# A mixture of experts regrouped into three stages

## What was changed

`shared_expert` does the norms and logits and, slab by slab, the whole shared expert without its routing weight, kept in `y_shared`; the dynamic weights are turned after its first three slabs. `route` runs the same VectorE chain (left out below), and beside it the 32 gate and up units of the dynamic experts: ScalarE takes silu and also copies up, GpSimd multiplies and keeps all 32 products in SBUF. The two exponentials of the chain are put ahead of ScalarE's units 5 and 25, the two counting products ahead of TensorE's unit 18. Four scratch tiles of the chain lie where the products of the last two slabs will be, so GpSimd waits for `mask_done` ahead of unit 24. `weigh_experts` weights the kept products, does the down products in two banks, weights `y_shared` on ScalarE, and adds both to x on GpSimd. The loops are unrolled, and the memory of `LatentRaw` is taken after `route`.

```diff
...
+def product3(eng, r, bank, hi, lo, s):
+    eng.matmul(bank[:, :], hi, r.h_hi[:, s, :], start=True, stop=False)
+    eng.matmul(bank[:, :], hi, r.h_lo[:, s, :], start=False, stop=False)
+    return eng.matmul(bank[:, :], lo, r.h_hi[:, s, :], start=False, stop=True)
...
+def shared_expert(nc, a, k, r):
...
+                def low(s):
+                    eng.wait_ge(h_kept, s + 1)
+                    eng.tensor_tensor(r.h_lo[:, s, :], hT[:, s % 2, :], r.h_hi[:, s, :].bitcast(F32), ALU.subtract).then_inc(low_done, 1)
...
+                norm.pool_rstd(eng, 1, 1)
+                low(0)
+                for s in range(B):
+                    if s + 2 < B:
+                        norm.pool_rstd(eng, s + 2, s % 2)
+                    if s + 1 < B:
+                        low(s + 1)
...
+                def gate_up(s, u):
+                    n = s * 2 + u - DYN_UNITS
+                    if n >= 2:
+                        eng.wait_ge(silu_done, n - 1)
+                    product3(eng, r, ps_g[u % 2], r.gate_hi[:, u, :], r.gate_lo[:, u, :], s).then_inc(gate_done, 1)
+                    if n >= 2:
+                        eng.wait_ge(product_done, n - 1)
+                    product3(eng, r, ps_u[u % 2], r.up_hi[:, u, :], r.up_lo[:, u, :], s).then_inc(up_done, 1)
+                def down(s, u):
+                    eng.wait_ge(product_done, s * 2 + u - DYN_UNITS + 1)
+                    if u == DYN_UNITS and s > 0:
+                        eng.wait_ge(y_kept, s)
+                    for t in range(T):
+                        last = eng.matmul(ps_y[:, t * P:(t + 1) * P], product[:, u % 2, t * P:(t + 1) * P], r.down[:, u, :],
+                                          start=(u == DYN_UNITS and t == 0), stop=(u == UNITS - 1), skip_group_check=True)
+                    last.then_inc(down_done, 1)
+                def logits(s):
+                    for t in range(T):
+                        at = (s * T + t) * E_ALL
+                        last = eng.matmul(ps_l[:, at:at + E_ALL], hT[:, s % 2, t * P:(t + 1) * P], gateT[:, :], start=True, stop=True)
+                    last.then_inc(logits_done, 1)
...
+                def turn_dyn(i):
+                    n = splits[i][0]
+                    eng.wait_ge(dyn_in, 3 * 16)
+                    if i == 0:
+                        eng.wait_ge(shared_hi, 3)
+                    else:
+                        eng.wait_ge(dyn_hi, i)
+                        eng.wait_ge(dyn_lo, i)
+                    for u in range(DYN_UNITS):
+                        last = eng.transpose(ps_w[:, u * P:(u + 1) * P], raw[n][:, u, :], k.ident[:, :])
+                    last.then_inc(dyn_turned, 1)
...
+                for s in range(B):
                     eng.wait_ge(h_done, s + 1)
...
+                    if s + 1 < B:
+                        norm.tensor_turn(eng, ps_t, s + 1, 1 - s % 2)
+                    eng.wait_ge(h_kept, s + 1)
+                    eng.wait_ge(low_done, s + 1)
+                    gate_up(s, DYN_UNITS)
+                    if s > 0:
+                        down(s - 1, UNITS - 1)
+                    logits(s)
+                    gate_up(s, UNITS - 1)
+                    down(s, DYN_UNITS)
+                    if s < 3:
+                        turn_dyn(s)
+                down(B - 1, UNITS - 1)
             @block.scalar
             def _(eng):
                 eng.wait_ge(g_turned, 1)
                 eng.activation(gateT[:, :], ps_l[:, 0:E_ALL], ACT.Copy).then_inc(g_done, 1)
...
+                def bend(s, u):
+                    n = s * 2 + u - DYN_UNITS
+                    eng.wait_ge(gate_done, n + 1)
+                    if n >= 2:
+                        eng.wait_ge(product_done, n - 1)
+                    eng.activation(silu_g[:, u % 2, :], ps_g[u % 2][:, :], ACT.Silu).then_inc(silu_done, 1)
+                modulate(0)
+                for s in range(B):
+                    if s + 1 < B:
+                        modulate(s + 1)
+                    bend(s, DYN_UNITS)
+                    bend(s, UNITS - 1)
+                    if s < 3:
+                        eng.wait_ge(dyn_turned, s + 1)
+                        eng.activation(flat(splits[s][1][:, 0:DYN_UNITS, :]), ps_w[:, :], ACT.Copy).then_inc(dyn_hi, 1)
...
+                def multiply(s, u):
+                    n = s * 2 + u - DYN_UNITS
+                    eng.wait_ge(silu_done, n + 1)
+                    eng.wait_ge(up_done, n + 1)
+                    if n >= 2:
+                        eng.wait_ge(down_done, n - 1)
+                    eng.tensor_tensor(product[:, u % 2, :], silu_g[:, u % 2, :], ps_u[u % 2][:, :], ALU.mult).then_inc(product_done, 1)
+                def keep(s):
+                    eng.wait_ge(down_done, s * 2 + 2)
+                    eng.tensor_tensor(r.y_shared[:, s, :, :], ps_y[:, :].rearrange("p (t d) -> p t d", t=T),
+                                      k.gates[:, s, 1, :].unsqueeze(1).to_broadcast([P, T, D]), ALU.mult).then_inc(y_kept, 1)
...
+                for s in range(B):
+                    if s + 2 < B:
+                        norm.vector_stats(eng, s + 2, s % 2)
+                    multiply(s, DYN_UNITS)
+                    if s > 0:
+                        keep(s - 1)
+                    if s + 2 < B:
+                        eng.wait_ge(norm.turned, s + 1)
+                        norm.vector_normalise(eng, s + 2, s % 2)
+                    multiply(s, UNITS - 1)
+                    if s < 2:
+                        eng.wait_ge(dyn_hi, s + 1)
+                        low_part(s, ps_w, 0, DYN_UNITS, dyn_lo)
+                    if s == 2:
+                        eng.wait_ge(dyn_hi, 3)
+                        eng.sem_inc(dyn_lo, 1)
+                keep(B - 1)
                 eng.wait_ge(logits_done, B)
...
+FIRST_EXP, COUNTING, SECOND_EXP = 5, 18, 25
+def route(nc, a, k, r):
...
+                for n in range(B * DYN_UNITS):
+                    s, u = divmod(n, DYN_UNITS)
+                    if n == SPARE * DYN_UNITS:
+                        eng.wait_ge(mask_done, 1)
+                    eng.wait_ge(silu_done, n + 1)
+                    eng.wait_ge(up_copied, n + 1)
+                    eng.tensor_tensor(r.product(s, u), silu_g[:, n % 2, :], up_kept[:, n % 2, :], ALU.mult).then_inc(product_done, 1)
+            @block.tensor
+            def _(eng):
+                for n in range(B * DYN_UNITS):
+                    s, u = divmod(n, DYN_UNITS)
+                    if n == COUNTING:
+                        eng.wait_ge(consts_in, 32)
+                        eng.wait_ge(pool_done, 1)
+                        eng.wait_ge(mask_done, 1)
+                        flat = mask[:, :, :].rearrange("p t e -> p (t e)")
+                        eng.matmul(ps_in[:, 0:TILES * E_DYN], causal[:, :], flat, start=True, stop=True)
+                        eng.matmul(ps_all[:, 0:TILES * E_DYN], ones[:, :], flat, start=True, stop=True).then_inc(counted, 1)
+                    if n >= 2:
+                        eng.wait_ge(silu_done, n - 1)
+                    product3(eng, r, ps_g[n % 2], r.gate_hi[:, u, :], r.gate_lo[:, u, :], s).then_inc(gate_done, 1)
+                    if n >= 2:
+                        eng.wait_ge(up_copied, n - 1)
+                    product3(eng, r, ps_u[n % 2], r.up_hi[:, u, :], r.up_lo[:, u, :], s).then_inc(up_done, 1)
+            @block.scalar
+            def _(eng):
+                for n in range(B * DYN_UNITS):
+                    if n == FIRST_EXP:
...
+                                       shifted[:, :, :].rearrange("p t e -> p (t e)"), ACT.Exp).then_inc(expo9_done, 1)
+                    eng.wait_ge(gate_done, n + 1)
+                    if n >= 2:
+                        eng.wait_ge(product_done, n - 1)
+                    eng.activation(silu_g[:, n % 2, :], ps_g[n % 2][:, :], ACT.Silu).then_inc(silu_done, 1)
+                    eng.wait_ge(up_done, n + 1)
+                    eng.activation(up_kept[:, n % 2, :], ps_u[n % 2][:, :], ACT.Copy).then_inc(up_copied, 1)
...
+def weigh_experts(nc, a, k, r, raw):
...
+                def copy_pair(s):
                     for at in (0, 32):
+                        last = eng.tensor_copy(pair[:, s % 2, :, at:at + E_ALL], r.weights[:, s * T:s * T + T, :])
                     last.then_inc(pair_done, 1)
...
+                copy_pair(0)
+                copy_pair(1)
+                raw.pool_setup(eng)
+                for s in range(B):
+                    if s + 2 < B:
+                        eng.wait_ge(turned, s + 1)
+                        copy_pair(s + 2)
+                    xs = k.x[:, s, :, :].rearrange("p t d -> p (t d)")
+                    eng.wait_ge(shared_weighed, s + 1)
+                    eng.tensor_tensor(xs, r.y_shared[:, s, :, :].rearrange("p t d -> p (t d)"), xs, ALU.add).then_inc(shared_added, 1)
+                    eng.wait_ge(shared_added, s + 1)
                     eng.wait_ge(scaled_done, s + 1)
...
```

(223 more changed lines are left out.)

317 lines of the change are left out of this document (138 added, 179 removed).

## The computation

```python
x = hidden_states.reshape(T, Hv)                 # normalised and modulated rows, T = 4096
full_logits = x @ gate_w.T                       # 8 dynamic experts and 1 shared
mult, sel = _sparse_mixer(dyn_logits)            # top 4, each with its own softmax
mult = jnp.where(slot_valid, mult, 0.0)
rw = jnp.zeros((T, E_DYN), x.dtype).at[rows[:, None], sel].add(mult)
rw = rw / jnp.sum(rw, axis=-1, keepdims=True)
mask_dyn = (rw > 0).astype(jnp.int32)
mask_dyn = mask_dyn * (jnp.cumsum(mask_dyn, axis=0) <= cap)      # capacity over all rows
gw = jax.nn.softmax(jnp.where(expert_mask == 0, -jnp.inf, full_logits), axis=-1)
gd = rw * jnp.sum(gw[:, :E_DYN], axis=-1, keepdims=True)
global_w = jnp.concatenate([gd, gw[:, E_DYN:]], axis=-1) * maskf
g = jnp.einsum('th,eih->tei', x, dyn_gate_w)     # inner size 64
u = jnp.einsum('th,eih->tei', x, dyn_up_w)
y_dyn = jnp.einsum('tei,ehi->teh', jax.nn.silu(g) * u, dyn_down_w)
out = jnp.einsum('te,teh->th', global_w[:, :E_DYN], y_dyn)
gs = jnp.einsum('th,fih->tfi', x, sh_gate_w)     # shared expert, inner size 256
us = jnp.einsum('th,fih->tfi', x, sh_up_w)
y_sh = jnp.einsum('tfi,fhi->tfh', jax.nn.silu(gs) * us, sh_down_w)
out = out + jnp.einsum('tf,tfh->th', global_w[:, E_DYN:], y_sh)
```

## Where the time went without the edit

| | |
|---|---|
| median of 3 runs | 1004.82 us (1002.94 to 1005.88) |
| profiled execution, and its span | 1004.75 us, 1002.8 us |
| linear attention ends, `fold_latent` begins | 264 us, 478 us |
| busy over the span: TensorE, VectorE, ScalarE, GpSimd | 81%, 62%, 43%, 42% |
| silu of one unit (ScalarE, 128x512) | 598 ns, 48 of them |
| product, weighting of one unit (VectorE, 128x512) | 682, 686 ns, 48 of each |
| one table load of ScalarE | 1283 ns, 2 from 264 to 480 us |
| reciprocal root of a slab (GpSimd) | 1039 ns, 8 of them |

### One profiled run, no edit

One profiled execution on the slowest core, in us unless ns is written; L12 is line 12 of the kernel. 1 busy time (PEld: TensorE's weight loads), 2 busy tenths in 40 slices (PEclk: granted clock), 3 DMA queues, 4 the chain that ended last, 5 costly groups with the idle time before them and its releaser, 6 DMA issues. The chain is left out here.

```text
span 1002.8 us, 15645 instructions
## 1 busy us (share of the span) xinstructions
PE 816.6 (81%) x4858; PEld 547.6 (55%) x4858; DVE 625.6 (62%) x1439; ACT 432.9 (43%) x772; POOL 416.6 (42%) x429
## 2 busy tenths in 40 slices
PE   3698889998363299999588999999999999884776
PEld 2355556665252178888445555555555556332665
DVE  4266657776447555555356778778777776623564
ACT  0434444442132032222025666657565757541553
POOL 7233323331250100110102957676675848581343
PEclk9989989999655589999558999999999999986799
DMA  6311111111100100000000000000000000000011
GB/s 218 102 32 37 30 35 42 43 43 43 49 0 3 49 12 2 0 0 0 1 0 2 1 2 1 2 2 1 1 0 1 1 1 2 1 1 25 11 32 42
DMA packets 24657, 21.70 MB, mean 22 GB/s; under 512 B 6339, under 2 KB 19378, under 8 KB 24347
## 3 DMA queue, kind: packets, MB, share of 16 engines
q1 hardware_dynamic: 24218, 20.89, 7.7%
q0 software_dynamic: 384, 0.13, 0.1%
HBM read 10.38 MB, written 2.11 MB: 12 GB/s over the span
## 5 line engine op out<-in xcount | busy, mean ns | idle before, releaser
L1751 DVE TENSOR_REDUCE a_top<-a_ps_m 128x1 f32<-128x512 f32 x256 | 166.8, 665 | 61.7 <-PE a_ps_m L1530 60.9
L1669 ACT ACTIVATE a_expo<-a_ps_s 128x512 f32<-128x512 f32 x256 | 149.6, 603 | 77.1 <-PE a_ps_s L1540 71.4
L1481 POOL TENSOR_TENSOR a_expo_sum<-a_expo_sum,a_expo 128x512 f32<-128x512 f32 x112 | 146.6, 1309 | 17.7 <-ACT a_expo L1669 6.6
L1530 PE MATMUL a_ps_m<-a_key_hi,a_q_hi 128*128 128x512 f32 x256 | 110.2, 436 | 12.2 <-DVE a_top L1751 9.1
L646 DVE TENSOR_TENSOR masked<-ps_e,causal 128x512 f32<-128x512 f32 x128 | 86.1, 684 | 50.9 <-PE ps_e L400 50.5
L1539 PE MATMUL a_ps_s<-a_q_both,a_key_hi 128*128 128x512 f32 x256 | 112.1, 438 | 1.2 <-ACT a_expo L1669 0.6
L1540 PE MATMUL a_ps_s<-a_q_hi,a_key_lo 128*128 128x512 f32 x256 | 102.7, 401 | 0.0
L1481 POOL TENSOR_TENSOR a_expo_sum<-a_expo 128x512 f32<-128x512 f32 x56 | 72.1, 1287 | 69.0 <-ACT a_expo L1669 68.9
L1720 DVE RECIPROCAL a_inverse<-a_total 128x64 f32<-128x64 f32 x128 | 66.3, 531 | 23.8 <-ACT a_total L1658 23.8
L400 PE MATMUL ps_e<-q_heads,k_stack 128*128 128x512 f32 x128 | 61.4, 538 | 23.6 <-DMA q_heads<-q_stack 22.2
L1539 PEld LDWEIGHTS a_ps_s<-a_q_both,a_key_hi 128*128 128x128 f32 x256 | 49.0, 192 | 56.4 <-ACT a_expo L1669 39.9
(11 more groups left out here) (318 smaller groups left out, 1668.5 us busy)
## 6 DMA issues: line engine op xcount, KB each, us to landing
q_heads<-q_stack SPq DMA_DIRECT2D x128, 64.0 KB, 2.0
x<-in_L_attn_x_dram SPq DMA_DIRECT2D x8, 256.0 KB, 2.9
gates<-gate_scratch SPq DMA_DIRECT2D x1, 2048.0 KB, 7.4
out_dram<-x SPq DMA_DIRECT2D x8, 256.0 KB, 2.3
spread_raw<-in_spread_dram SPq DMA_DIRECT2D x1, 1024.0 KB, 7.3
wmod<-in_L_wmod_dram SPq DMA_DIRECT2D x2, 384.0 KB, 3.6
f_wo<-in_L_attn_W_O_dram SPq DMA_DIRECT2D x1, 512.0 KB
z_w<-in_L_ffn_w_dram SPq DMA_DIRECT2D x2, 256.0 KB
```

The costliest lines, as they stand in the source:

```text
L1481: eng.tensor_tensor(expo_sum[:, h % RING, :], expo[:, h % RING, 0, :] if t == 1 else expo_sum[:, h % RING, :], expo[:, h % RING, t, :], AL ...
L1530: eng.matmul(ps_m[n % 2][:, :], q_hi[:, p, h, t * P:(t + 1) * P], key_hi[:, p, :], start=True, stop=True).then_inc(rough, 1)
L1669: eng.activation(expo[:, h % RING, t, :], ps_s[n % 2][:, :], ACT.Exp, scale=SCALE).then_inc(expo_done, 1)
L1751: eng.tensor_reduce(top[:, n:n + 1], ps_m[n % 2][:, :], AX.X, ALU.max).then_inc(top_done, 1)
```

## On the chip

New time over old: 0.9611, so faster.

The changed kernel takes 963.83 us (962.49 to 966.83), the kernel before 1005.03 us (1002.94 to 1005.88) beside it: a ratio of 0.9611, 95% interval 0.9586 to 0.9635, or 41 us less. The profiled spans are 960.6 and 1002.8 us.

What follows compares the result with a forecast made beforehand. TensorE was taken to bound the expert loop and little else in the 214 us stretch. New stages of 69, 53 and 53 us make 175, 39 less; about 5 us go back, leaving 971 us, range 957 to 990.

Steps and rivals of the forecast that it cites:

- 5 us of that given back: Whole stretch: about 5 us of the gain lost to clock at stage starts and waits not seen, leaving 971 us.
- the stages' sum: Norms to the end of the experts: three new stages together 175 us against 214, 39 us less.
- First stage: Norms with the shared expert: 50 us for eight slabs, 11 start, 4 dynamic turns, 4 tail; 69 us.
- the separate 8 us for weight turns and tail: Norms with the shared expert: 4 us for the dynamic turns and 4 us for the tail, beside the slabs.
- Second stage: Gate and up beside routing: 48 us of units plus 5 us for exponentials and table loads, 53 us.
- 48 us for 32 units: Gate and up beside routing: 32 units at 1.5 us each, 48 us.
- 5 us for the two exponentials with their table loads: Gate and up beside routing: 5 us added to the units for two exponentials and their table loads.
- GpSimd's product was priced from an addition: Gate and up beside routing: GpSimd multiplies at 1.28 us each, close behind TensorE's 1.47 us a unit.
- The estimate that the chain hides wholly beside the units: Gate and up beside routing: the 38 us routing chain hides below the stage's 53 us.
- Third stage: Weighting and down: 43 us for the slabs plus 10 us for start and tail, 53 us.
- VectorE's stacking and GpSimd's two additions: Weighting and down: stacking, scaling and two additions chain across slabs at 5.4 us each, above TensorE's 4.8 us.
- the case of a slower kernel: First and third stage: TensorE's clock stays at 0.50, some 70 us more, about 1036 us; chance of slower 0.06.

## Afterwards

### Why the prediction was right

The main cause of the 41 us is that TensorE's expert products now run where TensorE stood idle. With the same regrouped code, but the shared expert behind the norms and gate and up behind the routing chain, the kernel took 1003.69 us, 0.9994 of the kernel before (0.9971 to 1.0018): all of the gain is gone. Each pairing gives about half: with only the shared expert put back behind the norms, its stage took 86.87 us instead of 63.59; with only gate and up put back behind the chain, theirs took 82.7 us instead of 60.0.

- The prediction held that TensorE bounds the expert loop and little else before the change, and that the change moves its work beside the norms and the routing: right. The stretch from the norms to the end of the experts went from 214.70 to 171.31 us; TensorE's idle time in it fell from 58.4 to 26.9 us. The forecast was 39 us less from the stage sums, and 5 us of that given back; the stretch lost 43.4 us, and the kernel stands at 963.83 us against 971 forecast, inside the range of 957 to 990. That the stages' sum came out so near (171.3 us against 175) is in part luck: they missed by 5.4 us less, 7.0 more and 5.3 less.
- First stage (norms with the shared expert), forecast 69 us, measured 63.6. The first product began 12 us in (11 forecast), and a slab took 6.0 us (6.3 forecast; two normalisations three slabs apart began at 296.34 and 314.47 us). Most of the excess in the forecast was in the separate 8 us for weight turns and tail: from the first product at 278.85 us to the end at 330.49 there were 51.6 us, where 58 were allowed.
- Second stage (routing chain beside the dynamic experts' gate and up), forecast 53 us, measured 60.0: the term that was too small. It was made of 48 us for 32 units and 5 us for the two exponentials with their table loads. TensorE was busy for 48.6 us; it waited 7.7 us around the exponentials and once for a slow product of GpSimd, and between its last product and the end of the stage lay 3.65 us, for which the sum had no term. Behind the waits is a slowing that the forecast left out: GpSimd's product was priced from an addition that ran with VectorE less busy, 1.28 us; beside the routing chain it averaged 1.41 us, and the chain itself was stretched from 29.5 to 42.1 busy us of VectorE. ScalarE then waited 2.6 us for the second exponential's input, and TensorE stood 4.2 us there. With the products cut to 8 of 512 columns the waits were 3.9 us, the end 2.3 us and the stage 53.1 us. That this equals the forecast shows no more than that GpSimd is behind most of the miss: the cut removes its own time along with the mutual slowing, and no run separates the two. The estimate that the chain hides wholly beside the units held only in part: the units behind the chain took 49.4 us, beside it 60.0, so 22.7 of the chain's 33.3 us were hidden. The Trainium skill, on the page SBUF — State Buffer, section Who interferes with whom, says that a VectorE instruction with two SBUF inputs contends with a GpSimd instruction that reads SBUF, and the loser waits. The trace agrees: the choice of experts, a step of the routing chain with two SBUF inputs, went from 1.22 to 2.29 us, while the count of rows per expert, with one input in PSUM, stayed at 0.42 us beside a running product.
- Third stage (weighting and down products), forecast 53 us, measured 47.7. The forecast let VectorE's stacking and GpSimd's two additions set 5.4 us a slab; they did not. TensorE was busy 30.00 of 30.00 us from 400 to 430 us, and a slab took its own 4.94 us, near the 4.8 worked out for TensorE alone.
- The clock: the case of a slower kernel needed TensorE's granted clock to stay at 0.50 (1.2 GHz) in the first and third stage; it was priced at 70 us, where doubling the prediction's own slab times of 5.9 and 4.8 us makes about 78. The clock was 0.88 and 0.93 on average there, and 1.00 in the steady parts (283 to 325 and 400 to 430 us); in the first stage it was 0.53 from 270 to 283 us, around the start, when TensorE was busy for 7.5 of 13 us. The filling paid here a second time: with norms and routing run alone, at 0.50 and 0.52, the same work of TensorE over the three stages took 155.1 busy us instead of 144.4.

### What to carry to other kernels

When one stage is bound by TensorE and its neighbours leave TensorE idle, sum TensorE's own time over all of them and compare it with the whole stretch: 144 of 171 us after the change says that at most 27 us of idle time are left to fill there. Moving independent work into the gap is worth the gap less what the engines that share it lose to each other; price a GpSimd operation and VectorE's steps beside it from rows in which both were busy, and look first at VectorE's steps with two operands in SBUF. Give each stage's end, where the other engines finish behind TensorE, a term of its own. A step pinned at a fixed place of another engine's sequence, as the two exponentials are here, waits when it comes too early, and holds up the chain when it comes too late.

### What the runs showed of the hardware

- VectorE's steps beside GpSimd's products did not slow in proportion but each by up to about 1.1 us, whatever their own length: 0.41 to 1.52, 0.23 to 1.20, 1.22 to 2.29 us. The trace fits a step that waits for the product under way, and the next product that waits in turn: the choice of experts began at 350.17 us, the product beside it ended at 351.37, and the step ended at 352.46, 1.09 us later; the next product began at 351.45 us and took 2.17 us. A plain copy within SBUF was hit too; a sum of 256 columns that ran beside a product was not (0.41 us with and without).
- GpSimd suffered as well, but rarely: the median product took 1293 ns and the longest 2274, against 1288 and 1296 with the units put behind the chain, where VectorE was idle.
- Eight fills of about 1.8 us each on GpSimd, put between the norms' reciprocal roots, lengthened the first stage by 8.9 us (63.6 to 72.5), though GpSimd was busy for only 20.3 of 63.6 us without them. VectorE was slowed by them: its 32 normalising steps took 1042 ns on average where they took 484 without the fills (21.7 busy us against 13.6). Whether the fills also delayed the roots by their place in GpSimd's order is not shown. The two rows, without and with the fills:

```profile
L772 DVE TENSOR_SCALAR n_xn<-x,n_moments,n_rstd 128x128 f32<-128x128 f32 x32 | 13.6, 484 | 5.2 <-POOL n_rstd L757 5.2
L772 DVE TENSOR_SCALAR n_xn<-x,n_moments,n_rstd 128x128 f32<-128x128 f32 x32 | 21.7, 1042 | 5.0 <-POOL n_rstd L757 5.0
```
